# Cross-attention and feed-forward in fp32: three score maxima ahead of the first burst, the inverse behind the split

## The chip, the cores and the metric

The kernel runs on one core of one Trainium2 chip. The metric is the device time of one execution in microseconds (us), as a median over runs. TensorE multiplies (PE in the profile, with its weight loads as PEld), VectorE (DVE), ScalarE (ACT) and GpSimd (POOL) do the elementwise work, and the queue of SyncE (SP) starts most transfers. A line such as L459 is a line of the kernel file.

## The reference

There are 32 batches of 56 query rows and 1500 context rows, 128 wide, with 16 heads of 8 columns.

```
x = x + attention(key=ctx, value=ctx, query=layernorm(x))   # projections Wk, Wv, Wq, Wo with biases
      scores = q k^T / sqrt(8);  attn = softmax(scores);  attn v
x = x + relu(layernorm(x) W1[1] + b1[1]) W2[1] + b2[1]      # of 16 experts, number 1 has the whole gate
```

The softmax of each query and head needs its maximum over the 1500 keys before the exponentials (or another number close to it, as long as the same one is taken throughout).

## The kernel before, in words

The work is a software pipeline over the batches. One call of `step(b)` on each engine does three things at once: the scores, exponentials and attention products of batch b; the score maxima of batch b+1; and the transposes and key projections of batch b+2. Each engine has its own list of instructions, written out in order, and the lists meet only at semaphores. A step has four quarters (`slot` 0 to 3 in the code).

TensorE's list. Each quarter holds six scores, `score(b, n)` (L482, two matmuls each, 24 scores in a step): the 1500 keys are cut into 12 tiles of 125, and each tile has two halves of the heads. The halves take turns in two banks of PSUM, so `score(b, n)` waits until the exponential of score n-2 has read the bank. Behind the second score of a quarter stands a burst: `attend` for three tiles at once (L497, 48 small matmuls, four beside each other in the array). The burst of quarter 0 belongs to the batch before and completes its accumulators; those of quarters 1 to 3 belong to batch b. Between the scores stand the 24 maxima of batch b+1: `score_max` (L459) computes all scores of a pair of heads against 500 keys into one of three banks, and VectorE reduces that bank to one column of maxima (`reduce_max`, L827). A maximum from the fourth on waits until the one three places earlier has been reduced. `MX_PLACES` names the nine places for maxima in a quarter: in front of score 1, ahead of the step that turns the sums, ahead of the burst (`"attend"`), in front of scores 2 and 3, ahead of the transposes or projections (`"early"`), in front of scores 4 and 5, and at the quarter's end (`"late"`). `MX_COUNTS` says how many stand at each place in each of the four quarters: 6, 7, 7 and 4 before.

The transposes of the context (L420) come in quarter 0, units 0 and 1 at its early place and unit 2 at its end. The key projections (L435 to L438) follow in quarters 1 and 2, the value projections (L447) in 2 and 3. At the end of quarter 3 TensorE spreads the inverse of the sums (L514) and then turns the three bf16 parts of the shift into rows (`shift_rows`, L466). The shift is the negative maximum of the next batch, which the scores add through rows of `q_pack`.

VectorE's list in a step: `store_acc` (L806) copies the accumulators of batch b-1 behind the burst of quarter 0; then come the 24 reductions, with three `store_k_lo` (L850) between them at places that `K_LO_AT` names by quarter and number; in quarter 3 `invert_sums` (L811, L813), `split_shift` (L833 to L845, six small operations), two copies of the shift into `q_pack` (L872), and `store_attn` (L819, L822). The first `attend` of batch b waits for `store_acc` of batch b-1, since both use one bank.

ScalarE's list: the exponentials (L649) in the order of the scores; the copies of the transposed context (L664) behind exponential 3 (units 0 and 1) and behind exponential 5 (unit 2); the keys (L672); the values (L658); and at the end of quarter 3, behind exponential 23, the other two copies of the shift (L696). The first score of the next step waits for all four copies of the shift.

Of the kernel before, what the change touches and what calls it, by code (L numbers as in the profile page):

```python
# [42 lines left out]
def xattn_ffn_kernel(nc, x, ctx, Wk, bk, Wv, bv, Wq, bq, Wo, bo, W1, b1, W2, b2, out):  # L43
# [32 lines left out]
    LAST = SLOTS - 1  # L76
# [5 lines left out]


    MX_PLACES = (1, "sums", "attend", 2, 3, "early", 4, 5, "late")
    MX_COUNTS = ((0, 0, 0, 1, 1, 1, 1, 1, 1), (1, 0, 1, 1, 1, 0, 1, 1, 1), (1, 0, 1, 1, 1, 1, 1, 1, 0),
                 (1, 1, 1, 1, 0, 0, 0, 0, 0))
    MX_FIRST = [sum(sum(c) for c in MX_COUNTS[:s]) for s in range(SLOTS + 1)]
    assert MX_FIRST[-1] == MX
    K_LO_AT = {(1, 5): 0, (2, 0): 1, (2, 5): 2}
# [3 lines left out]
    with ExitStack() as es:  # L93
# [105 lines left out]
        def inside(b, d=0):  # L199

            return not isinstance(b.n, int) or 0 <= b.n + d < B

        def shift_copy(b1_, n):

            return (q_pack[3 * R:128, b1_.par, n // 2:G:2, PC * (n % 2):PC * (n % 2) + PC],
                    ps[R * n:R * n + R, X_BANK[0], 0:2 * PC].rearrange("p (h c) -> p h c", h=2))
# [156 lines left out]
        def _(pe):  # L363
# [87 lines left out]
            def score_max(b1_, n):  # L451
                c, p = n // PAIRS, n % PAIRS
                if c == 0 and p % 2 == 0:
                    pe.wait_ge(q_packed[p // 2], 16 * PACKS * (b1_.n + 1))
                if c in (0, 2) and p % 2 == 0:
                    pe.wait_ge(k_packed[c // 2][p // 2], 16 * PACKS * (b1_.n + 1))
                if n >= len(X_BANK):
                    pe.wait_ge(max_reduced, MX * b1_.n + n - len(X_BANK) + 1)
                mm(ps[0:PC, X_BANK[n % len(X_BANK)], 0:UC], q_mx[:, b1_.par, p // 2, PC * (p % 2):PC * (p % 2) + PC],  # L459
                   k_pack[0:3 * R, b1_.par, p // 2, UC * c:UC * c + UC],  # L460
                   start=True, stop=True).then_inc(max_scored, 1)
# [56 lines left out]
            def step(b, in_first=lambda: None):  # L518
                bm, b1_, b2_ = b.plus(-1), b.plus(1), b.plus(2)

                def maxima(slot, place):
                    if inside(b, 1):
                        at = MX_PLACES.index(place)
                        first = MX_FIRST[slot] + sum(MX_COUNTS[slot][:at])
                        for n in range(first, first + MX_COUNTS[slot][at]):
                            score_max(b1_, n)
# [222 lines left out]
        def _(dve):  # L749
# [22 lines left out]
            def add_row(which, lo, hi):  # L772

                vec.tensor_tensor(x_sb[:, lo:hi], x_sb[:, lo:hi],
                                  rows_all[:, which:which + 1, :].broadcast_to([128, hi - lo, D]), ALU.add
                                  ).then_inc(row_added, 1)
# [25 lines left out]
            def store_acc(bm):  # L802
                dve.wait_ge(av_done, KT * (bm.n + 1))
                if inside(bm, -1):
                    dve.wait_ge(attn_stored, bm.n)
                vec.tensor_copy(acc_sb[:], ps[:, O_BANK, 0:GC]).then_inc(acc_stored, 1)  # L806

            def invert_sums(bm):
                dve.wait_ge(sums_turned, bm.n + 1)
                sums = ps[0:PC, B_BANK, W:W + 2 * PC].rearrange("p (i c) -> p i c", i=2)[:, :, 0:PC:R]  # L810
                vec.reciprocal(inv_sum[:], sums).then_inc(sums_inverted, 1)  # L811
                dve.wait_ge(sums_inverted, 2 * bm.n + 1)
                vec.tensor_tensor(inv_mask[:], inv_sum[:].rearrange("p i (j o) -> p i j o", o=1).broadcast_to([PC, 2, G, R]),  # L813
                                  block_mask[:].rearrange("p i (o r) -> p i o r", o=1).broadcast_to([PC, 2, G, R]),
                                  ALU.mult).then_inc(sums_inverted, 1)

            def store_attn(bm):
                dve.wait_ge(inverse_spread, bm.n + 1)
                vec.tensor_tensor(picked[:], acc_sb[:], ps[:, B_BANK, 0:GC], ALU.mult).then_inc(attn_picked, 1)  # L819
                dve.wait_ge(attn_picked, bm.n + 1)  # L820

                vec.tensor_reduce(attn[:, bass.ds(bm.n, 1), :].rearrange("p b q -> p (b q)"),  # L822
                                  picked[:].rearrange("p (i q) -> p q i", i=HG), AX.X, ALU.add).then_inc(attn_stored, 1)

            def reduce_max(b1_, n):
                dve.wait_ge(max_scored, MX * b1_.n + n + 1)
                vec.tensor_reduce(mx[:, n % PAIRS, n // PAIRS:n // PAIRS + 1], ps[0:PC, X_BANK[n % len(X_BANK)], 0:UC], AX.X,  # L827
                                  ALU.max).then_inc(max_reduced, 1)

            def split_shift(b1_):  # L830

                dve.wait_ge(max_reduced, MX * (b1_.n + 1))
                vec.tensor_reduce(neg_max[:], mx[:], AX.X, ALU.max, negate=True).then_inc(shift_step, 1)  # L833
                dve.wait_ge(shift_step, 5 * b1_.n + 1)
                if inside(b1_, -1):
                    dve.wait_ge(shift_rowed, b1_.n)
                vec.tensor_copy(shift[:, :, 0], neg_max[:]).then_inc(shift_step, 1)
                dve.wait_ge(shift_step, 5 * b1_.n + 2)
                vec.tensor_tensor(rest1[:], neg_max[:], shift[:, :, 0], ALU.subtract).then_inc(shift_step, 1)
                dve.wait_ge(shift_step, 5 * b1_.n + 3)  # L840
                vec.tensor_copy(shift[:, :, 1], rest1[:]).then_inc(shift_step, 1)
                dve.wait_ge(shift_step, 5 * b1_.n + 4)
                vec.tensor_tensor(rest2[:], rest1[:], shift[:, :, 1], ALU.subtract).then_inc(shift_step, 1)
                dve.wait_ge(shift_step, 5 * b1_.n + 5)
                vec.tensor_copy(shift[:, :, 2], rest2[:]).then_inc(shift_split, 1)  # L845

            def store_k_lo(b2_, u):
                dve.wait_ge(k_hi_stored, UN * b2_.n + u + 1)
                cols = slice(UC * u, UC * u + UC)
                vec.scalar_tensor_tensor(k_lo[:, cols], ps[:, K_UNIT[u], 0:UC], bk_sb[:],  # L850
                                         k_hi[:, cols].bitcast(F32), ALU.add, ALU.subtract).then_inc(k_lo_stored, 1)

            def step(b, in_first=lambda: None):
                bm, b1_, b2_ = b.plus(-1), b.plus(1), b.plus(2)
                for slot in range(SLOTS):
                    if slot == 0 and inside(b, -1):
                        store_acc(bm)
                    for n in range(MX_FIRST[slot], MX_FIRST[slot + 1]):
                        at = slot, n - MX_FIRST[slot]
                        if at in K_LO_AT and inside(b, 2):  # L860
                            store_k_lo(b2_, K_LO_AT[at])
                            if K_LO_AT[at] == 1:
                                in_first()
                        if at == (LAST, sum(MX_COUNTS[LAST][:3])) and inside(b, -1):
                            invert_sums(bm)
                        if inside(b, 1):
                            reduce_max(b1_, n)
                    if slot == LAST and inside(b, 1):
                        split_shift(b1_)
                        dve.wait_ge(shift_rowed, b1_.n + 1)  # L870
                        for n in (0, 1):
                            vec.tensor_copy(*shift_copy(b1_, n)).then_inc(shift_stored[0], 1)  # L872
                    if slot == LAST and inside(b, -1):
                        store_attn(bm)
                    if inside(b) and not inside(b, 1):
                        if slot == 0:
                            dve.wait_ge(rows_stored, 1)
                            add_row(0, 0, TT)
                        if slot in O_AT:
                            add_attention(O_AT[slot])  # L880
# [4 lines left out]
            def add_attention(n):  # L885
                lo, hi = TB[n]
                dve.wait_ge(row_added, 1)
                dve.wait_ge(o_projected, n + 1)
                vec.tensor_tensor(x_flat[:, D * lo:D * hi], ps[:, OUT_BANK[n], 0:D * (hi - lo)], x_flat[:, D * lo:D * hi],
                                  ALU.add).then_inc(x1_stored, 1)  # L890
                dve.wait_ge(x1_stored, n + 1)
                row_stats(lo, hi, TT + lo)
# [54 lines left out]
```

## Time and profile before

| | us |
|---|---|
| three runs | 848.84, 849.2, 852.98; median 849.2 |
| the profiled execution | 849.06 |
| its span | 847.2 |
| TensorE: matmuls busy, weight loads busy | 800.9, 677.5 |
| VectorE busy | 685.5 |
| ScalarE busy | 559.6 |
| GpSimd busy | 435.5 |

The span is what the profiler saw between the first and the last instruction; the execution's own time has a little around it. Busy times of different engines lie beside each other, and a busy matmul is counted from its start to its modelled end, so matmuls overlap. The chain that ended last gives each instruction only the time by which it moved the end on, and there a pair of score matmuls counts 0.22 us and not twice its own duration. Idle time of an engine costs nothing as long as no one waits for what it does next.

### The profile page before, as it was taken

To read this page: it belongs to the slowest core of one execution; us is meant where nothing else is said; L and a number is where in the kernel's file an instruction comes from. 1 tells how busy PE (TensorE), PEld (TensorE's weight loads), DVE (VectorE), ACT (ScalarE), POOL (GpSimd) and SP (SyncE) were. 2 spreads that over 40 slices of the span, in tenths; PEclk is the share of its full clock that TensorE was granted. 3 is DMA by queue.
4 is the path that set the end of the run, shared out by engine and by line. 5 is a ranking of instruction groups with operands and counts; after the bars stand their busy time and mean duration, and the time that the engine had idled before them with its cause. 6 is when DMAs were issued, how large, how long until landed. Compare 5 with 4: busy or idle time off the path is not lost.

```text
span 847.2 us, 30031 instructions
## 1 busy us (share of the span) xinstructions
PE 800.9 (95%) x10221; PEld 677.5 (80%) x10221; DVE 685.5 (81%) x1386; ACT 559.6 (66%) x1148; POOL 435.5 (51%) x692
## 2 busy tenths in 40 slices
PE   3779999999999999999999999999999999999987
PEld 2468888888888888888888888888888888888875
DVE  5787888888888888888888888888888888888855
ACT  2447676767676667677676767676767676767663
POOL 6755565654445566544465655445656544455000
PEclk9999999999999999999999999999999999999999
DMA  4555555455555644555555445655554555555101
GB/s 141 154 152 138 153 138 147 132 137 141 142 149 131 159 131 129 145 139 144 148 147 139 133 124 133 157 148 146 146 137 130 133 145 138 150 131 125 35 3 43
DMA packets 58719, 112.10 MB, mean 132 GB/s; under 512 B 19490, under 2 KB 42404, under 8 KB 58692
## 3 DMA queue, kind: packets, MB, share of 16 engines
q1 hardware_dynamic: 46404, 100.72, 46.0%
q0 software_dynamic: 12288, 11.03, 5.1%
q8 instruction: 16, 0.26, 0.1%
q14 instruction: 11, 0.09, 0.0%
HBM read 26.02 MB, written 0.92 MB: 32 GB/s over the span
## 4 chain that ended last, share of the span: by engine, by line
PE 90%; DVE 5%; issue 2%; DMA 1%; ACT 1%; SPq 0%
PE ps L459 23%; PE ps L482 21%; PE ps L497 19%; PE ps L447 9%; PE ps L420 5%; PE ps L435 2%; PE ps L438 2%; PE ps L436 2%; DVE mx L827 2%; DMA ctx_rows<-in_ctx_dram 1%; PE ps L466 1%; PE ps L506 1%; PE ps L594 1%; PE ps L602 1%; PE ps L514 1%
## 5 line engine op out<-in xcount | busy, mean ns | idle before, releaser
L649 ACT ACTIVATE probs<-ps 125x448 f32<-125x448 f32 x768 | 379.1, 551 | 203.2 <-PE ps L482 202.1
L827 DVE TENSOR_REDUCE mx<-ps 112x1 f32<-112x500 f32 x768 | 474.4, 670 | 41.9 <-PE ps L459 36.7
L459 PE MATMUL ps<-k_pack,q_mx 96*112 96x500 f32 x768 | 322.0, 421 | 3.5 <-DVE mx L827 2.5
L482 PEld LDWEIGHTS ps<-q_pack,k_pack 128*125 128x125 f32 x1536 | 263.7, 188 | 49.9 <-issue 18.6
L482 PE MATMUL ps<-q_pack,k_pack 128*125 128x224 f32 x1536 | 286.8, 279 | 15.5 <-issue 13.8
L350 POOL DMA_DIRECT2D q_mx<-q_diag x384 | 189.1, 500 | 7.0 <-issue 6.3
L497 PE MATMUL ps<-probs,v_ext 125*32 125x112 f32 (+1 forms) x6144 | 173.7, 261 | 0.0
L459 PEld LDWEIGHTS ps<-k_pack,q_mx 96*112 96x112 f32 x768 | 135.3, 176 | 39.6 <-DVE mx L827 16.4
L497 PEld LDWEIGHTS ps<-probs,v_ext 125*32 125x32 f32 (+1 forms) x6144 | 141.3, 104 | 26.5 <-issue 15.1
L326 POOL CAST q_pack<-q_mx 96x896 fp32r<-96x896 f32 x32 | 29.7, 927 | 198.9 <-PE ps L482 193.6
L314 POOL TENSOR_TENSOR c_lo<-ctx_t,c_hi 128x500 fp32r<-128x500 f32 x93 | 117.7, 1266 | 17.1 <-POOL c_hi L311 17.1
L311 POOL CAST c_hi<-ctx_t 128x500 fp32r<-128x500 f32 x93 | 55.8, 600 | 116.1 <-ACT ctx_t L664 106.2
L447 PE MATMUL ps<-wv_sb,ctx_t 128*125 128x128 f32 x768 | 102.9, 277 | 0.0
L447 PEld LDWEIGHTS ps<-wv_sb,ctx_t 128*125 128x125 f32 x768 | 92.5, 189 | 0.1
L672 ACT ACTIVATE k_hi<-ps,bk_sb 128x500 fp32r<-128x500 f32 x96 | 65.4, 681 | 25.9 <-PE ps L438 24.1
L850 DVE SCALAR_TENSOR_TENSOR k_lo<-ps,bk_sb,k_hi 128x500 fp32r<-128x500 f32 x96 | 70.5, 735 | 13.1 <-ACT k_hi L672 12.5
L658 ACT COPY v_ext<-ps 125x512 f32<-125x512 f32 x96 | 56.3, 586 | 13.8 <-PE ps L447 11.5
L664 ACT COPY ctx_t<-ps 128x500 f32<-128x500 f32 x96 | 53.3, 588 | 16.6 <-PE ps L420 12.9
L420 PE MATMUL ps<-ident,ctx_rows 125*128 125x125 f32 x384 | 52.8, 274 | 7.7 <-DMA ctx_rows<-in_ctx_dram 7.7
L420 PEld LDWEIGHTS ps<-ident,ctx_rows 125*128 125x128 f32 x384 | 44.6, 143 | 10.9 <-issue 8.3
L806 DVE COPY acc_sb<-ps 128x224 f32<-128x224 f32 x32 | 12.5, 391 | 48.1 <-PE ps L497 48.1
L435 PE MATMUL ps<-c_hi,wk_lo 128*128 128x500 f32 x93 | 36.7, 394 | 0.0
(89 smaller groups left out, 476.9 us busy)
## 6 DMA issues: line engine op xcount, KB each, us to landing
k_pack<-k_hi SPq DMA_DIRECT2D x256, 125.0 KB, 2.4
ctx_rows<-in_ctx_dram SPq DMA_DIRECT2D x32, 750.0 KB
k_pack<-k_lo SPq DMA_DIRECT2D x128, 125.0 KB, 2.4
k_pack<-k_hi SPq DMA_DIRECT2D x256, 62.5 KB, 2.0
q_mx<-q_diag POOLq DMA_DIRECT2D x384, 28.0 KB, 2.1
k_pack<-k_lo SPq DMA_DIRECT2D x128, 62.5 KB, 2.0
x_sb<-in_x_dram SPq DMA_DIRECT2D x1, 896.0 KB, 5.5
out_dram<-probs SPq DMA_DIRECT2D x3, 256.0 KB, 2.3
```

The source lines that it names most:

```text
L314: nc.gpsimd.tensor_tensor(c_lo[:, cols], ctx_t[:, b2_.par, cols], c_hi[:, cols].bitcast(F32), ALU.subtract).then_inc(c_lo_made, 1)
L350: pool.dma_start(q_mx[R * term:R * term + R, b2_.par, g].bitcast(F32), q_diag[R * g:R * g + R, part].rearrange("p i q -> p (i q)").bitcast ...
L420: last = nc.tensor.transpose(ps[:, bank, KP * s:KP * s + KP], ctx_rows[:, b2_.par, UT * u + s], ident[0:KP, 0:KP])
L447: last = mm(ps[0:KP, V_UNIT[u], D * s:D * s + D], ctx_t[:, b1_.par, KP * t:KP * t + KP], wv_sb[:], start=True, stop=True)
L459: mm(ps[0:PC, X_BANK[n % len(X_BANK)], 0:UC], q_mx[:, b1_.par, p // 2, PC * (p % 2):PC * (p % 2) + PC], k_pack[0:3 * R, b1_.par, p // 2, U ...
L482: last = mm(ps[0:KP, S_BANK[half], GC * g:GC * g + GC], k_pack[:, b.par, 2 * half + g, KP * t:KP * t + KP], q_pack[:, b.par, 2 * half + g] ...
L497: last = mm(ps[R * j:R * j + hi - lo, O_BANK, PC * i:PC * i + PC], v_ext[:, b.par, t, j, lo:hi], probs[0:KP, 2 * (t % RING) + j // 2, GC * ...
L649: nc.scalar.activation(probs[0:KP, 2 * (t % RING) + half], ps[0:KP, S_BANK[half], 0:HALF], ACT.Exp, scale=SCALE).then_inc(exped, 1)
L658: copy(dst, src).then_inc(v_stored, 1)
L672: nc.scalar.activation(k_hi[:, UC * u:UC * u + UC], ps[:, K_UNIT[u], 0:UC], ACT.Identity, bias=bk_sb[:]).then_inc(k_hi_stored, 1)
L827: vec.tensor_reduce(mx[:, n % PAIRS, n // PAIRS:n // PAIRS + 1], ps[0:PC, X_BANK[n % len(X_BANK)], 0:UC], AX.X, ALU.max).then_inc(max_redu ...
L850: vec.scalar_tensor_tensor(k_lo[:, cols], ps[:, K_UNIT[u], 0:UC], bk_sb[:], k_hi[:, cols].bitcast(F32), ALU.add, ALU.subtract).then_inc(k_ ...
```

## The change

Three edits, all in the order of instructions. The counts become 7, 7, 7 and 3. In quarter 0 one maximum now stands in front of score 1 and two stand ahead of the burst; one each stands in front of score 3, at the early place, in front of score 4 and at the end. Quarter 3 loses the maximum behind its burst. On VectorE `store_acc` moves behind the first three reductions (`ACC_AT`), and `invert_sums` moves from ahead of the last reduction to behind `split_shift`. The quarters 1 and 2 keep their places, and every maximum in them has a number one higher.

```diff
     MX_PLACES = (1, "sums", "attend", 2, 3, "early", 4, 5, "late")
-    MX_COUNTS = ((0, 0, 0, 1, 1, 1, 1, 1, 1), (1, 0, 1, 1, 1, 0, 1, 1, 1), (1, 0, 1, 1, 1, 1, 1, 1, 0),
-                 (1, 1, 1, 1, 0, 0, 0, 0, 0))
+    MX_COUNTS = ((1, 0, 2, 0, 1, 1, 1, 0, 1), (1, 0, 1, 1, 1, 0, 1, 1, 1), (1, 0, 1, 1, 1, 1, 1, 1, 0),
+                 (1, 1, 1, 0, 0, 0, 0, 0, 0))
+    ACC_AT = (0, 3)
...
                 for slot in range(SLOTS):
-                    if slot == 0 and inside(b, -1):
-                        store_acc(bm)
                     for n in range(MX_FIRST[slot], MX_FIRST[slot + 1]):
                         at = slot, n - MX_FIRST[slot]
+                        if at == ACC_AT and inside(b, -1):
+                            store_acc(bm)
                         if at in K_LO_AT and inside(b, 2):
                             store_k_lo(b2_, K_LO_AT[at])
                             if K_LO_AT[at] == 1:
                                 in_first()
-                        if at == (LAST, sum(MX_COUNTS[LAST][:3])) and inside(b, -1):
-                            invert_sums(bm)
                         if inside(b, 1):
                             reduce_max(b1_, n)
                     if slot == LAST and inside(b, 1):
                         split_shift(b1_)
+                    if slot == LAST and inside(b, -1):
+                        invert_sums(bm)
+                    if slot == LAST and inside(b, 1):
                         dve.wait_ge(shift_rowed, b1_.n + 1)
                         for n in (0, 1):
                             vec.tensor_copy(*shift_copy(b1_, n)).then_inc(shift_stored[0], 1)
```

## Rows read from the trace of the kernel before

**Rows 1.** The page: busy us, share and instructions of each engine; the exponentials' group.
```profile
PE 800.9 (95%) x10221; PEld 677.5 (80%) x10221; DVE 685.5 (81%) x1386; ACT 559.6 (66%) x1148; POOL 435.5 (51%) x692
...
L649 ACT ACTIVATE probs<-ps 125x448 f32<-125x448 f32 x768 | 379.1, 551 | 203.2 <-PE ps L482 202.1
```

**Rows 2.** Who waited for whom, whole run: us in total, times, longest.
```profile
DVE acc_sb L806 <- PE ps L497: 48.1, 32, 2.5
...
PEld ps L459 <- DVE mx L827: 16.4, 74, 1.1
...
PE ps L482 <- issue: 13.8, 31, 0.5
...
PEld ps L466 <- DVE shift L845: 11.3, 32, 3.5
...
PE ps L459 <- DVE mx L827: 2.5, 5, 0.8
```

**Rows 3.** The chain that ended last, 419 to 444: start us, us, what.
```profile
419.00 0.69 PE ps L482 x4
...
420.97 0.41 PE ps L459
...
421.60 0.22 PE ps L459
...
422.26 0.85 PE ps L420 x8
...
424.66 0.21 PE ps L482 x2
...
431.05 0.36 PE ps L459
...
439.17 0.41 PE ps L459
439.58 0.43 PE ps L482 x4
...
440.89 0.53 PE ps L482 x4
...
443.31 0.69 PE ps L482 x4
```

**Rows 4.** The same chain in the last batch's step, behind a burst.
```profile
807.78 0.63 PE ps L482 x4
```

**Rows 5.** Timeline of the weight loads, 422 to 425: start us, us, instruction.
```profile
422.96 0.42 PEld L482 LDWEIGHTS ps<-q_pack,k_pack 128*125 128x125 f32 x2
...
424.36 0.33 PEld L482 LDWEIGHTS ps<-q_pack,k_pack 128*125 128x125 f32 x2
```

**Rows 6.** Timeline of the matmuls that belong to these loads.
```profile
423.19 0.38 PE L482 MATMUL ps<-q_pack,k_pack 128*125 128x224 f32 x2
...
424.50 0.38 PE L482 MATMUL ps<-q_pack,k_pack 128*125 128x224 f32 x2
```

**Rows 7.** Timeline of VectorE, 428 to 442; in brackets the idle time before.
```profile
428.85 0.68 DVE L827 TENSOR_REDUCE mx<-ps 112x1 f32<-112x500 f32 x1 [0.32 <-PE ps L459]
...
436.09 3.01 DVE L827 TENSOR_REDUCE mx<-ps 112x1 f32<-112x500 f32 x5
...
439.25 0.43 DVE L813 TENSOR_TENSOR inv_mask<-inv_sum,block_mask 112x256 f32<-112x256 f32 x1
...
440.33 0.18 DVE L833 TENSOR_REDUCE neg_max<-mx 112x8 f32<-112x24 f32 x1
...
441.40 0.18 DVE L845 CAST shift<-rest 112x8 bf16<-112x8 f32 x1
```

**Rows 8.** Timeline of ScalarE, 422 to 443.
```profile
422.81 1.05 ACT L664 COPY ctx_t<-ps 128x500 f32<-128x500 f32 x2
...
423.75 1.00 ACT L649 ACTIVATE probs<-ps 125x448 f32<-125x448 f32 x2
...
442.42 0.70 ACT L696 CAST q_pack<-ps 32x224 fp32r<-32x224 f32 x2
```

## The prediction

> **What bounds the kernel now.** I read the page first, then the waits, then the chain that ended last over two batches, then the single engines over the same stretch. On the page TensorE's matmuls are busy for 95% of the span, VectorE for 81% [rows 1]. The waits [rows 2] say whose idle time counts. VectorE's longest wait is the one the change goes at: 48.1 us in 32 pieces, about 1.5 us a batch, in which it sits in front of the accumulator copy (L806) until the attend burst is over. TensorE's matmuls wait on VectorE's maxima for only 2.5 us in the whole run. The weight loads show more (16.4 us on maxima, 11.3 us on the shift), but a load runs ahead of its matmul, so part of that is hidden.
>
> The chain [rows 3] is TensorE's own work, piece behind piece. One batch step takes 443.31 - 419.00 = 24.31 us. The only hole that the chain shows in it is in front of a step's first score: 13.8 us in 31 pieces, 0.45 us each [rows 2]. What ends this hole is named nowhere, but the times do: ScalarE's two shift copies start at 442.42 and take 0.70, so end at 443.12, and the score starts 0.19 later [rows 3, 8]. They stand behind the step's last two exponentials on ScalarE. So the reader should see a kernel bound by TensorE's order of work, with ScalarE closing the loop at the step's end, and VectorE with slack: after its catching up in the first quarter it idles again in the second (0.32 us in front of L827 at 428.85 [rows 7]) before its first k_lo. A lead won earlier is lost there.
>
> **The change part by part.** All durations are from the profiled execution: span 847.2 us, its own time 849.06 us, 0.14 us under the median of 849.2. Nothing is added or removed: 24 maxima a step, as before, the same copies, the same two inverse operations. What changes is the order, and with it who waits.
>
> *(a) One maximum moves from the last quarter into the first, on TensorE.* A maximum in a row of work costs 0.22 us (421.60). The first instruction behind a burst costs more: a maximum there takes 0.41 (420.97 and 439.17), so 0.19 on top. In the first and in the last quarter it will now be a score that stands behind the burst. The last batch, which has no maxima, shows this: four score matmuls behind a burst take 0.63 [rows 4], elsewhere 0.43 (439.58), so 0.20 on top. The surcharge is the same to 0.01. The step's first four scores take 0.69 (419.00), 0.26 over the ordinary, for the start after the hole and the passage to the burst; both stay, now at the first score and in front of the burst. The last quarter loses a maximum behind its burst, 0.41, and its scores pay 0.20: -0.21. The first quarter pays one more maximum and the surcharge's change: +0.23. By counting alone the step is 0.02 us longer, which over 31 steps is 0.6 us. That is the sum if nothing waits.
>
> *(b) What is late next: the scores at the start of the second quarter.* In the first quarter the context transposes now stand behind five maxima (0 to 4) instead of three (0 to 2), so they come 2 x 0.22 + 0.01 = 0.45 us later after the step's start than the 422.26 - 419.00 = 3.26 us of now. Between the transposes and the seventh score (424.66) stood three maxima; now there are two, since place 5 is empty. So TensorE would reach that score only 0.45 - 0.22 = 0.23 us later than now, but ScalarE comes 0.45 us later with what the score needs. ScalarE's order is written out: the two context copies behind the transposes (from 422.81, 1.05 us for both), and behind them exponentials 4 and 5 (from 423.75, 1.00 for both) [rows 8]. Score 6 waits for exponential 4, as both use the same score bank, and score 7 for exponential 5. The copies start as the transposes end, and the rest follows without a hole, so the whole of ScalarE's chain moves by 0.45.
>
> Is there slack to swallow the difference of 0.22? Exponential 4 ends at about 423.75 + 0.55 = 424.30, 0.55 being the mean of one on the page [rows 1]. The weight load of score 6 starts at 424.36, and its matmul at 424.50, a lead of 0.14, where the pair before it has 422.96 to 423.19, a lead of 0.23 [rows 5, 6]. So this load is held by the exponential already now, and only its matmul is still in time: the chain passes 424.66 without a hole. How short the lead may be is not shown. Its bounds are 0 (all 0.14 is slack) and 0.14 (none is). I take one matmul's pitch, 0.43 / 4 = 0.11, because the load ahead of a matmul normally runs beside one matmul; 0.14 - 0.11 leaves 0.03 of slack. The stall is then 0.22 - 0.03 = 0.19 us a step, with bounds of 0.08 and 0.22. Score 7 has the same slip and the same gate and adds nothing of its own. Behind them stand, in TensorE's order, the second quarter's burst and all that follows, so the stall goes into the step.
>
> *(c) Accumulator copy behind three maxima.* VectorE reduces the first three maxima beside the burst and copies then. A reduction takes about 0.6 us (436.09, five in 3.01 [rows 7]); three of them, 1.9 us, begin some 0.8 us into the step (the hole's score, the maximum, its way to VectorE) and end near 2.7; the burst, which ends 420.97 - 419.00 = 1.97 us into the step today, then ends near 2.6. So the copy comes at the burst's end as before, and the second quarter's burst, which waits for it, is over 3 us away. Cost 0. If the cover went (copy late by one reduction) it would still be in time. The gain, 1.5 us of VectorE's idle time, lands in front of its first k_lo, where it waits for TensorE anyway: 0.
>
> *(d) Inverse of the sums behind the split.* Five reductions now stand between the third k_lo and the split, not six, and no inverse. They end at 436.09 + 3.01 = 439.10. The split takes 441.40 + 0.18 - 440.33 = 1.25, the inverse some 0.65 (its second half 0.43 from 439.25, its first 0.2 ahead of it). The masks are then ready near 441.0; TensorE comes for them near 441.42 - 0.21 = 441.2, 441.42 being 440.89 and the 0.53 of the four scores from there. Behind the masks wait the shift's two matmuls, and behind these on ScalarE the copies that end the step's hole; but those are not free to start before the exponentials, near 442.42 - 0.21. A slip of 0.1 is covered by a margin of some 0.3. Cost 0. A gain from the earlier split is not there either, for the same reason: the hole ends with ScalarE.
>
> *(e) Waits that come to stand in the open.* Maximum 0 waits for the packed queries and keys. Today they stand behind the burst, whose work covers their handling, now right behind the hole at the step's start. The transfers are long there; the price is of handling alone. No row shows it; bounds are 0 and the 0.19 from the copies' end to the first score, which contains such handling. I take 0, since matmuls of the first score cover it, and keep the upper end.
>
> Sum per step: 0.45 - 0.22 + 0.19 - 0.21 = 0.21. Transposes stand beside scores in batches 0 to 29, 30 steps: 6.3 us. The prologue's maxima are paced by VectorE in either order, the last batch has none: 0. 849.06 + 6.3 = 855.4, against the median 855.5. I give 855.4.
>
> One rule of the Trainium skill would have it otherwise. On rows: matmuls 95%, weight loads 80%, VectorE 81% [rows 1]. The page "Perfetto Trace Analysis", section "Identifying the Most-Contended Engine", holds matmul busy time to be a bad measure for TensorE and wants LDWEIGHTS busy time instead; by it VectorE at 81% would be as contended as TensorE at 80%, and its 48.1 us of waits the first thing to remove, which would put the time as low as 801 us. The trace's chain speaks against it here, as its pieces are TensorE's without holes; of rival 2's chance below I give it 0.02.
>
> **The rivals.** *Rival 1: only the order changes* (849.7 us: 849.06 + 0.6). The slip of (b) is swallowed because the load's lead can shrink to nothing or the exponentials come earlier than I count. For it: the same load is held today and costs nothing. Against: the slip of 0.22 is larger than the whole lead of 0.14. At the far bound, 0.08 of stall, the time is 849.06 + 30 x 0.10 = 852.1, still within half a percent.
>
> *Rival 2, faster: VectorE's lead pays.* The maximum ahead of the third quarter's burst takes 0.36 (431.05), 0.14 above the ordinary, and the waits put such delays down to VectorE's maxima. If the lead lasts to there, and the fourth quarter's has as much to give, 31 x 0.28 = 8.7 us go: 840.4 us; with (b) beside it, 846.7. Against: both quarters lie behind k_lo copies in front of which VectorE waits, in both orders. It decides if VectorE is never idle between the first quarter and its first k_lo.
>
> *Rival 3, slower still: the handling of (e) is exposed as well.* 30 x (0.21 + 0.19) = 12 us: 861 us. For it: TensorE's queue has no work ahead there. Against: most of that 0.19 is the signal's way.
>
> **How the numbers follow.** Forecast 0.56, rival 1 0.25, rival 2 0.11, rival 3 0.08. A measurement here tells 0.5% (4.2 us) from no change: under 845.0 is faster, above 853.4 slower. Slower: 0.08 and most of the forecast, 0.54: 0.62. Same: rival 1 and the forecast's lower edge, 0.27. Faster: rival 2, 0.11. The forecast's own range is 852.1 to 856.3 (the stall at its bounds, 0.10 and 0.24 a step). To hold 8 in 10, the range takes in rival 1 and part of the way to rival 3: 848 to 859.
>
> **What would show it.** In the changed profile: the step near 24.5 us; a wait of TensorE's matmuls on ScalarE's exponentials at L482, some 0.2 us a step, where the chain now passes without one; the wait of VectorE for the burst nearly gone; the hole at the step's start unchanged near 0.45; the shift's load no longer waiting on VectorE. I am wrong if no wait on the exponentials shows up in the second quarter, if the first score behind the burst costs much less than 0.2 extra, or if the hole at the step's start moves.

## The result, and the profile after

The changed kernel takes 856.37 us (median of 9 runs, 854.71 to 857.67) against 849.42 of the kernel before (9 runs): a ratio of 1.0083, with a 95% interval of 1.0059 to 1.0107. It is slower by 7 us, where 6.3 were forecast; the interval leaves out a ratio of 1, though the difference is under 1%. In the profile after, the lines from L86 on have moved down by one, and those behind the change in VectorE's list (from L872 on) by two: L459 is now L460, L482 is L483.

The engine line of the page answers to [rows 1], the waits to [rows 2] (engine, what waits for what: us in total, times, longest):

```profile
PE 809.3 (95%) x10221; PEld 676.0 (79%) x10221; DVE 688.0 (80%) x1386; ACT 560.1 (65%) x1148; POOL 435.4 (51%) x692
```

```profile
DVE mx L828 <- PE ps L460: 76.7, 173, 1.6
...
PE ps L483 <- issue: 18.5, 31, 0.6
...
PEld ps L483 <- ACT probs L650: 10.6, 39, 0.6
...
DVE acc_sb L807 <- PE ps L498: 5.6, 18, 1.8
...
PE ps L483 <- ACT probs L650: 1.7, 4, 0.4
```

Two more lines of the kernel before belong beside these:

```profile
DVE mx L827 <- PE ps L459: 36.7, 68, 2.1
...
PEld ps L482 <- ACT probs L649: 3.3, 7, 0.6
```

VectorE's 48.1 us of waiting for the burst are down to 5.6, but its waits for maxima are up from 36.7 to 76.7: 42.5 us went and 40.0 came, so its idle time has moved. The weight loads of the scores now wait 10.6 us for exponentials in 39 places, where it was 3.3 us in 7. The matmuls' own wait on them is 1.7 us in both kernels, so whoever reads only the matmuls' list misses it. The chain that ended last shows what it costs (start us, us, what; one step of the loop):

```profile
399.36 0.47 PE ps L483 x2
...
402.03 0.41 PE ps L483 x2
...
403.12 0.86 PE ps L421 x8
...
405.28 0.41 PE ps L483 x2
...
411.87 0.36 PE ps L460
...
418.36 0.32 PE ps L460
418.68 1.29 PE ps L498 x48
419.97 0.63 PE ps L483 x4
420.59 0.88 PE ps L448 x8
421.47 0.53 PE ps L483 x4
422.00 0.22 PE ps L515 x2
422.22 0.10 PE ps L467 x2
...
423.29 0.61 issue
423.89 0.48 PE ps L483 x2
```

The step is 423.89 - 399.36 = 24.53 us, against 24.31 [rows 3]. The pair at 405.28 is score 6, the first of the second quarter. It takes 0.41 where it took 0.21, though no burst stands in front of it. ScalarE's timeline says what it waits for:

```profile
403.66 1.05 ACT L665 COPY ctx_t<-ps 128x500 f32<-128x500 f32 x2
404.60 1.00 ACT L650 ACTIVATE probs<-ps 125x448 f32<-125x448 f32 x2
```

```profile
405.21 0.29 PEld L483 LDWEIGHTS ps<-q_pack,k_pack 128*125 128x125 f32 x2 [0.24 <-ACT probs L650]
```

Exponential 4 starts at 404.60 and takes 0.55, so it ends at 405.15. The weight load of score 6 starts at 405.21, having waited 0.24, as the timeline of the weight loads says. Between the transposes' start and score 6 lie now 405.28 - 403.12 = 2.16 us of TensorE's work, before it was 424.66 - 422.26 = 2.40 [rows 3], while ScalarE's chain behind the transposes is as long as it was. This wait of score 6 for exponential 4 is called the gate below.

### The profile page after: what moved, and what is told of

Read it like the earlier page. It is cut to its first block, busy times and chain, and to the rows that moved or that the text cites. A ratio compares the mean times of both kernels' runs of the same rounds, so it can differ in the third digit from the quotient of the medians.

```text
span 855.8 us, 30031 instructions
## 1 busy us (share of the span) xinstructions
PE 809.3 (95%) x10221; PEld 676.0 (79%) x10221; DVE 688.0 (80%) x1386; ACT 560.1 (65%) x1148; POOL 435.4 (51%) x692
## 4 chain that ended last, share of the span: by engine, by line
PE 93%; issue 2%; DVE 2%; DMA 1%; ACT 1%; SPq 0%
PE ps L483 23%; PE ps L460 23%; PE ps L498 19%; PE ps L448 10%; PE ps L421 5%; PE ps L436 3%; PE ps L439 2%; PE ps L437 2%; DMA ctx_rows<-in_ctx_dram 1%; PE ps L595 1%; PE ps L507 1%; PE ps L515 1%; DVE mx L828 1%; PE ps L603 1%; PE ps L380 1%
## 5 line engine op out<-in xcount | busy, mean ns | idle before, releaser
L828 DVE TENSOR_REDUCE mx<-ps 112x1 f32<-112x500 f32 x768 | 476.2, 671 | 78.4 <-PE ps L460 76.7
L460 PE MATMUL ps<-k_pack,q_mx 96*112 96x500 f32 x768 | 313.7, 418 | 1.9 <-DVE mx L828 1.3
L483 PE MATMUL ps<-q_pack,k_pack 128*125 128x224 f32 x1536 | 295.5, 284 | 20.1 <-issue 18.5
L483 PEld LDWEIGHTS ps<-q_pack,k_pack 128*125 128x125 f32 x1536 | 255.8, 187 | 72.0 <-issue 34.7
L460 PEld LDWEIGHTS ps<-k_pack,q_mx 96*112 96x112 f32 x768 | 134.6, 178 | 26.5 <-issue 12.7
L874 DVE CAST q_pack<-ps 32x224 fp32r<-32x224 f32 x64 | 24.6, 385 | 20.5 <-PE ps L467 19.5
```

The source lines that it names most:

```text
L483: last = mm(ps[0:KP, S_BANK[half], GC * g:GC * g + GC], k_pack[:, b.par, 2 * half + g, KP * t:KP * t + KP], q_pack[:, b.par, 2 * half + g] ...
```

## The experiments

All are edits of the kernel before or of the changed kernel. Times are medians, ratios are against the kernel before, on the same chip.

**E1, the gate put into the kernel before.** One maximum goes from behind the transposes to ahead of them, nothing else.

```diff
-    MX_COUNTS = ((0, 0, 0, 1, 1, 1, 1, 1, 1), ...
+    MX_COUNTS = ((0, 0, 0, 1, 1, 2, 1, 0, 1), ...
```

> The kernel before with one edit: in the first quarter the maximum in front of score 5 moves to the early place, ahead of the context transposes (counts 0,0,0,1,1,2,1,0,1). Nothing moves between quarters, VectorE's list is as before. Theory of the gate (ScalarE's copies and exponentials 4 and 5 follow the transposes rigidly, scores 6 and 7 wait for them): the transposes come 0.23 us later, score 6 would be reached at the old time, so it waits 0.23 - 0.03 = 0.20 us in each of 30 steps: 849.4 + 6 = 855.4 us, a step of 24.53. Rival (the cost lies in the burst of the first quarter, in the copy behind the reductions or in the inverse behind the split): none of these is touched, so no change, 849.4.

Measured: 860.84 us, ratio 1.0119 (1.0088 to 1.0150). Slower, as the theory said, but by twice as much. Its chain has two places instead of one:

```profile
406.86 0.60 PE ps L459 x2
...
409.63 0.40 PE ps L482 x2
```

Score 6 takes 0.40, which is the forecast stall. The two maxima ahead of the transposes take 0.60 where two ordinary ones take 0.45: maximum 3 waits for the reduction of maximum 0, which stands behind the accumulator copy. I had not counted this second wait. The two places together add 0.33 us to the step shown in this chain (428.45 - 403.81 = 24.64), so 30 steps make 9.9 of the 11.2 us; the rest was not traced to a place.

**E9, the same gate without the second wait.** The early maximum stands in front of score 1, and VectorE reduces it ahead of the copy.

```diff
-    MX_COUNTS = ((0, 0, 0, 1, 1, 1, 1, 1, 1), ...
+    MX_COUNTS = ((1, 0, 0, 1, 1, 1, 1, 0, 1), ...
...
-                    if slot == 0 and inside(b, -1):
-                        store_acc(bm)
...
+                        if at == (0, 1) and inside(b, -1):
+                            store_acc(bm)
```

> The kernel before with the gate alone, this time without a second wait: the first quarter keeps six maxima, the first of them stands in front of score 1 and is reduced ahead of the accumulator copy, so that four maxima instead of three stand ahead of the transposes and two instead of three between them and score 6 (counts 1,0,0,1,1,1,1,0,1). Quarter 4 and the inverse are as before. Theory of the gate: transposes 0.22 us later, score 6 reached at the old time, 0.20 us of wait at score 6 in each of 30 steps, a step of 24.52, 855.4 us. In the kernel with the maximum moved behind the burst 0.14 us more went to maximum 3, which waited for the reduction of maximum 0; here it should not. Rival (the 860.8 there came from something other than these two waits): 849.4 or 860.

Measured: 855.11 us, ratio 1.0069 (1.0047 to 1.0090). The last quarter and the inverse are those of the kernel before.

```profile
399.68 0.47 PE ps L482 x2
...
405.36 0.40 PE ps L482 x2
...
424.19 0.47 PE ps L482 x2
```

A step of 24.51 us and a score 6 of 0.40. Moving one maximum across the transposes inside the first quarter, with the copy moved so that no second wait arises, is enough for the loss.

**E2, the gate taken out of the changed kernel.** All three edits stay in; one maximum goes back behind the transposes.

```diff
-    MX_COUNTS = ((1, 0, 2, 0, 1, 1, 1, 0, 1), ...
+    MX_COUNTS = ((1, 0, 2, 0, 1, 0, 1, 1, 1), ...
```

> The changed kernel with one edit: the first quarter's early maximum goes back behind the transposes, to the place in front of score 5 (counts 1,0,2,0,1,0,1,1,1). Theory of the gate: transposes and score 6 then both come 0.23 us later than in the kernel before, nothing waits, only the reckoned 0.02 us a step is left: 849.4 + 0.6 = 850 us, a step of 24.35. Rival (the burst, the copy or the inverse costs): all three edits are still in, so it stays at 856.4.

Measured: 849.67 us, ratio 1.0004 (0.9987 to 1.0021): no change against the kernel before.

```profile
395.26 0.47 PE ps L483 x2
...
419.59 0.48 PE ps L483 x2
...
425.52 0.22 PE ps L483 x2
```

Score 6 (425.52) is back at 0.22, the step at 24.33. So the burst's new place, the copy behind three reductions and the inverse behind the split together cost the 0.02 us a step that counting gave. Each of them by itself, in the changed kernel, was not run. The weight loads' wait on exponentials is back too, from 10.6 us to 3.5:

```profile
PEld ps L483 <- ACT probs L650: 3.5, 8, 0.6
```

**E3, the gate taken out on ScalarE's side.** TensorE's and VectorE's lists are those of the changed kernel.

```diff
-                        for u in T_AT.get((slot, when), ()):
+                        for u in {(0, EARLY): (0,), (0, LATE): (1, 2)}.get((slot, when), ()):
                             store_ctx_t(b, b2_, u)
```

> The changed kernel with one edit on ScalarE alone: the copy of the second transposed unit stands behind exponentials 4 and 5 instead of ahead of them. Theory of the gate: exponential 4 starts about 0.47 us earlier, the stall at score 6 goes, 850 us and a step of 24.35, though TensorE's and VectorE's lists are those of the changed kernel. If something later in the step misses the second copy (the split of the context on GpSimd, 0.9 us later for that unit), less of it comes back. Rival (TensorE's order itself is longer, by the surcharge behind bursts or by waits handled in the open): no change, 856.4.

Measured: 855.44 us, ratio 1.0076 (1.0053 to 1.0098). The expectation was wrong. Only half of the stall went, and the time alone can't tell this from the changed kernel.

```profile
404.80 0.31 PE ps L483 x2
```

```profile
404.04 0.98 ACT L650 ACTIVATE probs<-ps 125x448 f32<-125x448 f32 x2 [0.29 <-PE ps L483]
```

Score 6 takes 0.31, between 0.22 and 0.41. The step in this chain is 423.33 - 398.87 = 24.46 us, 0.07 under the changed kernel's, which is 2 us in 30 steps. Exponential 4 now stands free on ScalarE but idles 0.29 us for score 4, which itself stands behind the transposes and one maximum. I had looked at ScalarE's queue and not at what the exponential reads. That ScalarE's order holds score 6 is shown by the half that went; that the gate is all of the loss in a step, to about 0.03 us, is shown by E2 and E9.

**E4, the inverse behind the split, alone.**

```diff
-                        if at == (LAST, sum(MX_COUNTS[LAST][:3])) and inside(b, -1):
-                            invert_sums(bm)
...
                     if slot == LAST and inside(b, 1):
                         split_shift(b1_)
+                    if slot == LAST and inside(b, -1):
+                        invert_sums(bm)
```

> The kernel before with the inverse of the sums moved behind the split and nothing else. Theory: in the old counts the split ends 0.6 us earlier, the inverse some 0.4 us after TensorE would take its masks, so TensorE waits at L514 but the wait falls into the hole in front of the next step's first score, which ScalarE ends: no change, 849.4, up to +0.1 us a step (852) if the masks come later than the hole can cover. Rival (the inverse is what made the change slower): 0.2 us a step, 855 or more.

Measured: 860.37 us, ratio 1.0131 (1.0105 to 1.0156). The expectation was wrong by 8 us. TensorE's list of waits, and VectorE's timeline:

```profile
PE ps L514 <- DVE inv_mask L813: 23.6, 30, 1.0
```

```profile
420.60 0.68 DVE L827 TENSOR_REDUCE mx<-ps 112x1 f32<-112x500 f32 x1 [0.52 <-PE ps L459]
...
422.70 0.43 DVE L813 TENSOR_TENSOR inv_mask<-inv_sum,block_mask 112x256 f32<-112x256 f32 x1
```

In the old counts the last maximum stands behind the last burst, so VectorE idles 0.52 us for it, and the split starts no earlier for the inverse having gone. The inverse then comes 0.8 us too late, 23.6 us in 30 waits, more than the hole at the step's end can hide. In the changed kernel the last maximum stands ahead of the burst, and the weight loads of L515 wait for the masks only 0.3 us in the whole run, in 2 places. So the same edit delays TensorE there by nearly nothing. The edits can't be priced one by one.

**E5, the accumulator copy first again in the changed kernel.**

```diff
+                    if slot == 0 and inside(b, -1):
+                        store_acc(bm)
...
-                        if at == ACC_AT and inside(b, -1):
-                            store_acc(bm)
```

> The changed kernel with the accumulator copy back at the head of VectorE's list, so that the three early maxima wait to be reduced until the burst is over. Theory: maximum 3, which needs the bank of maximum 0, then comes some 0.8 us late and the transposes and all behind them with it: about 0.6 to 0.8 us a step on top of the changed kernel, 875 to 881 us. So the move of the copy is needed for the new counts. Rival (VectorE's place in the first quarter does not matter): 856.4.

Measured: 891.8 us, ratio 1.0503 (1.0456 to 1.0550). Right in its direction, too small in its size: 1.2 us a step over the changed kernel. From its chain and VectorE's timeline:

```profile
417.00 1.33 PE ps L498 x48
...
419.47 0.48 PE ps L460
...
420.17 0.38 PE ps L460
420.54 0.85 PE ps L421 x8
```

```profile
418.44 0.39 DVE L807 COPY acc_sb<-ps 128x224 f32<-128x224 f32 x1 [2.46 <-PE ps L498]
```

Maximum 3 (419.47) follows the burst's end by 1.14 us, where one score of 0.41 lies between them in the changed kernel: 0.73 late, as expected. Maximum 3 also takes 0.48 where it took 0.23 (402.44 in the chain of the changed kernel), and maximum 4 (0.38) waits for the next reduction; these two I had not counted. The transposes start 420.54 - 418.33 = 2.21 us behind the burst's end, where it was 403.12 - 402.03 = 1.09, so the loss of 1.1 to 1.2 us a step has arisen by there.

**E6, the hole at the step's start.** The hole stands in every step of both kernels. If ScalarE's order makes it, it can be moved.

```diff
                             products(slot, EARLY)
+                            if slot == LAST and inside(b, 1):
+                                shift_rows(b1_)
...
                     if slot == LAST and inside(b, -1):
                         spread_inverse(bm)
-                    if slot == LAST and inside(b, 1):
-                        shift_rows(b1_)
...
                             stores(slot, EARLY)
+                            if slot == LAST and inside(b, 1):
+                                act.wait_ge(shift_rowed, b1_.n + 1)
+                                for i in (2, 3):
+                                    copy(*shift_copy(b1_, i)).then_inc(shift_stored[1], 1)
...
                             exponent(b, SU * slot + n)
-                    if slot == LAST and inside(b, 1):
-                        act.wait_ge(shift_rowed, b1_.n + 1)
-                        for n in (2, 3):
-                            copy(*shift_copy(b1_, n)).then_inc(shift_stored[1], 1)
```

> The changed kernel with the shift's two matmuls moved ahead of scores 22 and 23 on TensorE, right behind the value projection, and ScalarE's two copies of the shift ahead of exponentials 22 and 23. Theory: the hole in front of a step's first score is made by ScalarE's order (value copy, exponentials 22 and 23, then the shift copies); with the copies ahead the first score needs exponential 22 only, and since the split is ready 0.3 us before the value projection ends, nothing waits for it: most of the hole's 0.6 us goes, the stall of 0.2 at score 6 stays: some 0.4 us a step, 856.4 - 12 = 844 us. Rival (the hole is something else, a loop's branch or VectorE's copies): no gain, 856 or more.

Measured: 843.78 us, ratio 0.9938 (0.9915 to 0.9960). The first score now follows exponential 22, and the chain runs through ScalarE's two copies and this exponential:

```profile
390.33 0.34 ACT q_pack L695
...
391.06 0.55 ACT probs L650
...
391.65 0.48 PE ps L483 x2
```

**E8, the same edit in the kernel before.**

> The kernel before with the shift's rows early and nothing else. There the split ends 0.7 us after the value projection, so TensorE would wait for it in front of scores 22 and 23: the hole moves rather than goes. Theory: about -0.5 + 0.7 us a step less what the later instructions give back, 849 to 856 us, no gain. If it gains as much as in the changed kernel, VectorE's earlier split is not what the early rows need.

Measured: 855.44 us, ratio 1.0056 (1.0028 to 1.0083). The weight loads' wait on the shift is three times what it was (11.3 us [rows 2]), and the matmuls themselves now wait too:

```profile
PEld ps L466 <- DVE shift L845: 32.5, 32, 3.4
PE ps L466 <- DVE shift L845: 26.4, 32, 3.2
```

In E6 the same loads wait 1.9 us in one place. So the earlier split, which the change brings and which is worth nothing in the changed kernel, is what lets the shift's rows go early.

**E7, E6 and E2 together.**

> The two edits together in the changed kernel: the maximum back behind the transposes and the shift's rows early. Theory: both gains add, 850 - 12 = 838 us, faster than either kernel. Rival (one bottleneck hides behind the other): no better than the better of the two alone.

Measured: 835.98 us, ratio 0.9846 (0.9800 to 0.9893): 7.8 us under E6, where E2 gave 6.7 under the changed kernel. The two add. What is left of the wait at the step's start:

```profile
411.72 0.55 ACT probs L650
...
412.31 0.48 PE ps L483 x2
```

**E10, and three of the shift's copies on VectorE.**

```diff
-                                for i in (2, 3):
+                                for i in (3,):
...
-                        for n in (0, 1):
+                        for n in (0, 1, 2):
                             vec.tensor_copy(*shift_copy(b1_, n)).then_inc(shift_stored[0], 1)
...
-                    for stored in shift_stored:
-                        pe.wait_ge(stored, 2 * (b.n + 1))
+                    for stored, copies in zip(shift_stored, (3, 1)):
+                        pe.wait_ge(stored, copies * (b.n + 1))
```

> The kernel with the shift's rows early and the maximum back, and of the shift's four copies VectorE makes three and ScalarE one. Theory: the first score of a step now waits for exponential 22, which stands behind ScalarE's two copies; with one of them gone it ends 0.35 us earlier, the score can start when the late value projection ends or VectorE's third copy is done: 0.2 to 0.3 us a step, 836 - 7 = 829 us. Rival (VectorE's third copy, 0.42 us, takes its place): 836 or more.

Measured: 830.6 us, ratio 0.9773 (0.9740 to 0.9806). The chain passes from the late value projection to the first score without a hole:

```profile
408.65 1.03 PE ps L448 x8
409.68 0.31 PE ps L483 x2
```

This is the fastest version here, 2.3% under the kernel before. It has the change's three edits in it, less one maximum's place.

## Why the prediction came out as it did

*What bounds the kernel* held. TensorE's order and ScalarE at the step's end set the time; VectorE's idle time was worth nothing: in E2 its wait for the burst is 5.6 us too, and the time is that of the kernel before. The Trainium skill's page "Perfetto Trace Analysis", section "Identifying the Most-Contended Engine", taken by the weight-load share that it names for TensorE, would have had VectorE relieved first, at 81% against 80%. Here the runs speak against it: E10 is 2.3% faster than the kernel before with VectorE busier, 698.4 us against 685.5.

*(a), the count.* The surcharge behind a burst is the same for a score: four scores at 419.97 take 0.63, as the last batch had shown [rows 4], and the pair at 402.03 takes 0.41 against 0.22. The Trainium skill's page "TensorEngine Tiling (Array Packing)", section "Key Properties", says that a change of the tiling mode drains TensorE; the trace is in line with it, with 0.19 to 0.20 us at each burst's end, be it a maximum or a score that follows. E2 measures (a) with (c), (d) and (e) beside it: 24.33 against 24.31, the 0.02 that was reckoned.

*(b), the gate.* The transposes start 3.76 us into the step, where 3.26 + 0.45 = 3.71 were forecast; the stall at score 6 is 0.20, where 0.19 were. The slack of 0.03, taken between bounds of 0 and 0.14, was the open term. From the start of score 6's load to the end of its two matmuls it was 424.88 - 424.36 = 0.52 us [rows 5, 6], and it is 405.69 - 405.21 = 0.48 now, so the slack was 0.04.

```profile
405.22 0.47 PE L483 MATMUL ps<-q_pack,k_pack 128*125 128x224 f32 x2
```

The value was near, but the reason given for it did not hold. The load was to keep a lead of 0.11 over its matmul; the lead went from 0.14 to 0.01, and the two matmuls take 0.47 where they took 0.38. So the closeness of this one term is luck, though the gate itself is as forecast. E9 brings the loss in by the gate, and E2 takes it away by the gate. Rival 1 fell by that.

*(c), the accumulator copy.* Free, as said: by E2, and by its 0.23 us of idle in the timeline in place of 1.5.

```profile
402.18 0.39 DVE L807 COPY acc_sb<-ps 128x224 f32<-128x224 f32 x1 [0.23 <-PE ps L498]
```

What the prediction did not say is how much it would cost not to move it: E5.

*(d), the inverse.* Free in the sum, but not in the form that was forecast. The hole was to stay at 0.45; it is 18.5 / 31 = 0.60. TensorE no longer waits for the shift, so L515 and L467 take 0.32 together and not the 0.49 from 441.42 to the end of L466 in the chain before, and it comes to the hole earlier. Its end has not moved: from the end of the early value projection to the next step's first score it is 423.89 - 421.47 = 2.42 us, and before it was 443.31 - 440.89 = 2.42. So ScalarE's chain is what counts, as argued, and the sentence that the hole stays was wrong. E4 shows that the reason given, one reduction fewer ahead of the split, holds only because the last maximum has moved.

*(e), waits in the open.* Free: the first two scores take 0.47 + 0.21 = 0.68, and took 0.69 as one piece. Rival 3 fell. The prediction's remark that most of the 0.19 is the signal's way has no support: the load of score 6 starts 0.06 after exponential 4 ends, and in E6 the first score starts 0.04 after exponential 22. What else the 0.19 holds stays open.

*Rival 2.* The maxima ahead of the third and fourth burst still take 0.36 and 0.32 (411.87, 418.36): no lead arrives there.

*The signs to look for.* The waits on the exponentials were forecast for the matmuls' list; they stand in the weight loads' list, and their cost of 0.20 is seen in the chain. The prediction also counted a move of the hole at the step's start as a sign that it was wrong, and the hole moved, by 0.15. That step, that the hole stays, did fail; it cost nothing, since what TensorE gained ahead of the hole the hole took up.

*The sum.* 0.21 a step was forecast, and the step shown is 0.22 longer. From the first score of the second batch to that of the thirty-first lie 29 steps: (783.76 - 78.47) / 29 = 24.32 us before and (791.79 - 80.54) / 29 = 24.53 after, so 0.21 longer. In 30 steps that is 6.2 of the 7 us.

Outside these steps the prediction expected nothing, and there it missed. The profiled execution of the changed kernel was one of its slower ones, 857.67 us, 8.6 us above the one of the kernel before. Of these, 2.5 us lie ahead of the first score (57.44 against 54.96), 5.4 us in all 31 steps, as the first and the last became shorter by 0.41 and 0.16, and 0.7 us behind the last batch's scores. The prologue was put at 0 because VectorE paces its maxima in either order. In the chain before it does; in the changed kernel's chain a part of this stretch is TensorE's own maxima, at 0.51 us each where one takes 0.23 in a step. First a piece of the kernel before, then one of the changed kernel:

```profile
33.82 6.53 DVE mx L827 x11
```

```profile
39.88 2.53 PE ps L460 x5
```

TensorE was granted less clock there (columns: stretch, its length, busy time of PE, PEld, DVE, ACT, POOL with counts, granted clock, DMA share, GB/s), first the kernel before, then the changed one:

```profile
33.00:55.30 22.30, 15.88 (x73) 10.87 (x73) 19.84 (x36) 5.51 (x10) 15.19 (x24) 0.94 0.57 152
```

```profile
33.00:57.50 24.50, 20.82 (x76) 14.65 (x76) 18.75 (x37) 6.24 (x12) 15.21 (x24) 0.72 0.47 128
```

Both stretches end at the first scores of batch 0. Of the 2.5 us, 1.0 stand already at the first maximum (34.31 against 33.30), ahead of everything that was changed. Whether the order or the clock made the rest is open. The clock alone does not sort the runs: E2 had 0.84 from 33.00 to 54.50 and its first score at 54.52, E9 had 0.90 from 33.00 to 57.00 and its first score at 57.42. So the forecast holds for the step, and that its total comes within 1 us of the median is luck in part.

## What to carry to other kernels

When work moves across an instruction that starts another engine's chain, count it twice: once as time on its own engine, and once as a shift between that chain and whoever waits for its end. A wait that costs nothing today is found on the weight loads: a load that starts right as its releaser ends is already at the edge, and the lead to its matmul is an upper bound of the slack; here 0.04 of 0.14 us was slack. A gain on an engine with slack (here the earlier split) pays only when the order of the bounding engine is changed to use it.

## What the runs showed that was not expected

The price of an edit depended on the others: the inverse behind the split costs 11 us alone (E4) and nothing that shows with the new counts (E2), and the early shift rows cost 5.9 us in the kernel before (E8) and gain 12.6 in the changed one (E6).
